# Six instead of five tiles of each middle image transposed by DMA, two of them halved on ScalarE

## The edit

A sixth tile, number 6, of each middle image is moved. Tiles 2 and 6 of the middle images are halved on ScalarE, one plane of 128 x 1024 in one instruction: tile 2 in slots 3 and 4, tile 6 in slots 6 and 7, each after that slot's exponentials. GpSimd halves tiles 0, 1, 4 and 5. Writes wait for a semaphore of their own for ScalarE's planes.

```diff
-FIRST_MOVED, MOVED, LAST_MOVED = (0, 2), (3, 2), (2, 0)
+FIRST_MOVED, MOVED, LAST_MOVED = (0, 2), (3, 3), (2, 0)
...
+BY_SCALAR = (2, 6)
+HALVED_IN = {3: (2, 0), 4: (2, 1), 6: (6, 0), 7: (6, 1)}
...
+        def halved_by_scalar(b, tile):
+            return 0 < b < STEPS - 1 and tile in BY_SCALAR
+        def halved_before(b, tile, by_scalar):
+            return len([1 for c in range(b + 1) for t in moved_tiles(c) if (c, t) < (b, tile)
+                        and halved_by_scalar(c, t) == by_scalar])
...
             def write_halves(b, tile):
                 n = moved_tile(b, tile)
-                sp.wait_ge(halves_ready, HALVE_PIECES * (n + 1))
+                if halved_by_scalar(b, tile):
+                    sp.wait_ge(scalar_halves_ready, 2 * (halved_before(b, tile, True) + 1))
+                else:
+                    sp.wait_ge(halves_ready, HALVE_PIECES * (halved_before(b, tile, False) + 1))
                 sp.dma_start(planes[n], halves[n % PLANES][:, :, :]).then_inc(halves_written[n % PLANES], 16)
...
                 def halve_if(tile):
-                    if now and tile in moved_tiles(a):
+                    if now and tile in moved_tiles(a) and not halved_by_scalar(a, tile):
                         halve(a, tile)
...
+            def halve_plane(b, tile, h):
+                if tile in moved_tiles(b) and halved_by_scalar(b, tile):
+                    n = moved_tile(b, tile)
+                    if h == 0:
+                        act.wait_ge(exp_done, TILES * b + tile + 1)
+                        wait(act, halves_written[n % PLANES], 16 * (n // PLANES))
+                    act.activation(halves[n % PLANES][:, h, :], probs[b % 2][:, tile, :].bitcast(U16)
+                                   .rearrange("p (k h) -> p h k", h=2)[:, h, :], ACT.Copy) \
+                        .then_inc(scalar_halves_ready, 1)
...
                         normalised_half(a + 1, after.source, slot - 3 - late(a))
+                    if now and slot in HALVED_IN:
+                        halve_plane(a, *HALVED_IN[slot])
```

More of the change, by code:

```diff
@@ L243, in two_blocks @@
         halves_ready = sem("halves_ready")
+        scalar_halves_ready = sem("scalar_halves_ready")
         halves_written = [sem(f"halves_written{i}") for i in range(PLANES)]
```

## The program it belongs to

```python
# x: (32, 128, 32, 32); two blocks one after the other, each on every image:
hn = group_norm(x)                         # 32 groups in the first block, 8 in the second
q, k, v = conv1x1(hn, wq, bq), conv1x1(hn, wk, bk), conv1x1(hn, wv, bv)
attn = softmax(q^T k * C ** -0.5)          # 1024 x 1024 for each image
x = x + conv1x1(v attn^T, wo, bo)
```

## Baseline

| | |
|---|---|
| time, median of 2 runs | 264.7 us (264.38 to 265.02) |
| profiled execution, its time | 263.14 us |
| its span, slowest core (cores 254.5 to 261.4) | 261.4 us |
| busy: PE, DVE | 248.3 us (95%), 223.4 us (85%) |
| busy: ACT, POOL | 174.3 us (67%), 171.4 us (66%) |
| DMA queue q1, share of 16 engines | 73.0% |
| DMA issues: planes<-halves, probs<-planes | 34 each, 4.7 and 6.4 us to landing |

### Profiler output for the unedited kernel

How to read it: one execution, slowest core, us unless ns; L and a number is a source line. 1 busy time by engine, 2 the same in 40 slices (tenths; PEclk the granted TensorE clock), 3 DMA queues, 4 the chain that set the end, 5 groups by cost and what they waited for, 6 DMA issues and landing times.

```text
span 261.4 us, 3940 instructions; the slowest of 8 cores (254.5 to 261.4 us)
## 1 busy us (share of the span) xinstructions
PE 248.3 (95%) x1257; PEld 204.6 (78%) x1257; DVE 223.4 (85%) x429; ACT 174.3 (67%) x316; POOL 171.4 (66%) x254
## 2 busy tenths in 40 slices
PE   6999999998899998999999999999899999998993
PEld 6988887785687887888887888878688877886882
DVE  2579997778799998999999999999889779988593
ACT  1237967664778748797678777875679766777350
POOL 4506934299599995999589967999399919110100
PEclk9999999999999999999999999999999999999998
DMA  6800179969955998599958987699959997763411
GB/s 137 265 0 4 80 147 136 261 157 237 165 149 182 281 202 162 199 231 207 209 117 233 285 188 145 226 177 250 208 148 285 257 206 138 263 161 74 165 45 40
DMA packets 80005, 45.88 MB, mean 176 GB/s; under 512 B 71792, under 2 KB 73328, under 8 KB 79984
## 3 DMA queue, kind: packets, MB, share of 16 engines
q1 hardware_dynamic: 79984, 45.63, 73.0%
HBM read 6.82 MB, written 20.97 MB: 106 GB/s over the span
## 4 chain that ended last, share of the span: by engine, by line
PE 41%; DMA 16%; DVE 15%; ACT 8%; issue 8%; POOL 5%; SPq 5%; POOLq 0%; DVEq 0%; ACTq 0%
DMA probs<-planes 11%; PE ps_out L956 6%; PE ps_out L958 5%; PE ps_out L957 5%; DVE ps_scores L1330 5%; PE ps_scores L1040 5%; ACT probs L863 4%; PE ps_scores L1041 4%; PE ps_scores L1043 4%; SPq L535 4%; POOL halves L659 4%; DMA planes<-halves 3%; PE ps_trans L1074 3%; DVE probs_t_low L1369 3%; PE ps_scores L929 2%
## 5 line engine op out<-in xcount | busy, mean ns | idle before, releaser
L659 POOL COPY halves<-probs 128x512 uint16<-128x512 uint16 x136 | 90.1, 708 | 5.5 <-ACT probs L863 5.5
L863 ACT ACTIVATE probs<-ps_scores,neg_max 128x1024 f32<-128x1024 f32 x62 | 69.2, 1116 | 36.4 <-DVE neg_max L1330 36.3
L1330 DVE CUSTOM_DVE_ANT_0 ps_scores<-ps_scores,row_term 128x1024 f32<-128x1024 f32 x62 | 76.0, 1226 | 4.9 <-PE ps_scores L1043 3.9
L956 PE MATMUL ps_out<-probs_t_high,v_high 128*128 128x512 f32 x124 | 54.3, 438 | 4.6 <-DVE scaled L1389 3.9
L1369 DVE TENSOR_TENSOR probs_t_low<-probs,probs_t_high 128x512 fp32r<-128x512 f32 (+1 forms) x55 | 52.0, 945 | 0.0
L1040 PE MATMUL ps_scores<-hn_s_high,g_high 128*128 128x512 f32 x122 | 49.9, 409 | 0.0
L958 PE MATMUL ps_out<-probs_t_high,v_low 128*128 128x512 f32 x124 | 48.9, 395 | 0.0
L957 PE MATMUL ps_out<-probs_t_low,v_high 128*128 128x512 f32 x124 | 48.6, 392 | 0.0
L1041 PE MATMUL ps_scores<-hn_s_low,g_high 128*128 128x512 f32 x122 | 48.0, 393 | 0.0
L838 ACT ACTIVATE probs_t_high<-probs 128x512 fp32r<-128x512 f32 (+1 forms) x55 | 39.6, 719 | 11.2 <-DMA probs<-planes 10.5
L680 POOL TENSOR_TENSOR image<-scaled,image 128x512 f32<-128x512 f32 x14 | 18.8, 1346 | 31.6 <-DVE scaled L1389 31.5
(11 more groups left out here) (164 smaller groups left out, 349.5 us busy)
## 6 DMA issues: line engine op xcount, KB each, us to landing
planes<-halves SPq DMA_DIRECT2D x34, 512.0 KB, 4.7
scale<-inverses SPq DMA_DIRECT2D x8, 512.0 KB, 4.9
image<-in_x SPq DMA_DIRECT2D x3, 512.0 KB, 7.4
out<-image SPq DMA_DIRECT2D x3, 512.0 KB, 7.0
inverses<-inv_rows SPq DMA_DIRECT2D x8, 128.0 KB
probs<-planes SPq DMA_TRANSPOSE x34, 6.4
image<-in_x SPq DMA_DIRECT2D x2, 256.0 KB, 3.6
w_raw<-in_weights SPq DMA_DIRECT2D x4, 128.0 KB, 5.5
```

Of the source, the lines that this page charges most:

```text
L659: pool.tensor_copy(halves[n % PLANES][:, :, keys], words[:, :, keys]).then_inc(halves_ready, 1)
L863: act.activation(probs[parity][:, tile, :], scores_banks(a, tile)[:, :], ACT.Exp, scale=-1.0, bias=neg_max[parity][:, tile:tile + 1], accu ...
L956: pe.matmul(ps, stationary[HIGH], moving[HIGH], start=start, stop=False)
L1330: dve.tensor_tensor_reduce(out=banks[:, :], in0=banks[:, :], in1=row_term[parity][:, tile:tile + 1].broadcast_to([P, N]), scale=-1.0, scal ...
```

## Expected

The prediction took the in-order DMA queue to bound the kernel: 6 x 3.8 = 23 us for the sixth tile's fetches and writes, less 6 for slack and catching up, gives 264.7 + 17 = 282 us, between 269 and 290.

## On the chip

Change in run time: +8.7%.

The kernel with the change took 287.1 us (median of 11 runs, 284.6 to 298.7), the kernel before 263.7 us on the same chip (median of 10); the ratio is 1.087, with a 95% interval of 1.081 to 1.093. It is slower by 8.7%.

A forecast was written before the change was run, and what follows sets the result against it.

The forecast's parts named there:

- The queue's loop gets longer by a fetch and a write: In-order DMA queue, middle images: a sixth tile starts each later image's fetches later, taking the period from 28.8 to about 32.5 us.
- 282 us, between 269 and 290: Whole kernel: predicted time and range, from 264.7 + 17 us; slower by over 2% given 0.85.
- The size of the fetch and write: DMA queue: a fetch of 3.1 to 3.4 us and a write of about 0.6, 3.8 per loop, 23 over six images.
- The 6 us taken off: Subtracted from the queue's 23 us: the first loop has some slack, and the last image, with two moved tiles, catches some up.
- ScalarE's planes of 4.4 us for each image mostly fit: ScalarE, middle images: four planes of about 1.1 us each mostly fit on an engine busy for 22.5 of 31 us.
- TensorE and the queue run at nearly the same speed before: Around a middle image before the change: queue period 28.8 us, TensorE busy 29.83 of 31 us.
- A sixth tile asks for some 5 us of DMA time: 16 DMA engines, 93% busy: some 5 us of DMA time per tile, so a sixth asks for more than the period has.
- The rival, 260 us: DMA queue: long issues only overlap other work, six waits stay, TensorE gains; no own chance, within 2% got 0.10.
- TensorE gets 6 x 1.3 us back: TensorE, in the rival case: eight fewer transposes per middle image, 0.16 us each, give back most of 6 x 1.3 us.

## Review

### Why the prediction was right, and where it was not

The 8.7% has two causes of nearly the same size. The main one is the transposing fetch of the sixth tile, on the queue that issues all DMAs in order: with that one fetch left out of each of the six middle images, and everything else of the change in place, the kernel took 274.8 us, 4.6% over the kernel before, so the fetch is worth 4.1 points, 11 us. In the change 69% of the chain of waits is the queue and its DMAs; without the fetch it is 12%. The second cause is the halving on ScalarE: with its four planes for each image and no sixth tile at all the kernel took 273.1 us, 3.9% over before, 10 us. The 0.7 points that are left, for writing the sixth tile, are inside the noise.

Point by point:

- *The queue's loop gets longer by a fetch and a write, from 28.8 to about 32.5 us, and this sets the end.* The number came out: from 29.2 to 32.7 us in the mean of eight cores. The reason holds for a part. Without the sixth fetch the period is 31.6 us, and with five tiles and ScalarE's planes 30.7, while the queue is on 1% of the chain of waits: there it follows slower engines. With the fetch it sets the pace of the later images.
- *282 us, between 269 and 290.* The measured 287.1 lies within the range and 5 us above the number.
- *The size of the fetch and write, 3.8 us for each loop, 23 us in all, less 6.* Too large. The fetch was worth 11 us in both kernels in which it was left out (with the planes on ScalarE and with all halving on GpSimd), 1.8 us for each image, and the write some 0.7%, not clear of noise. The issue times of 3.1 to 3.4 us were taken for the price, but some of the time was there already as slack: before the change the queue stood 51 us waiting for GpSimd's halves, 25 us of it at the start, and after it 24.6 us, of which 22.5 are one wait at the start. The 6 us taken off are half right: the first three middle images lost at most 0.4 us each to the fetch, but the last image doesn't catch up; from its first exponential to the end it took 50.8 us, and 46.7 without the fetch (means of eight cores).
- *ScalarE's planes of 4.4 us for each image mostly fit, since it is busy for 22.5 of 31 us.* This step failed. A plane took 1.05 us, as estimated, but the two pairs of planes, each tried alone on five tiles, cost 3.0% and 3.2%, and together 3.9%. The average of the stage hid two things. In slots 3 and 4 ScalarE has a run of copies without a gap, so the exponentials went from 2.81 and 3.35 us apart to 3.76 and 3.74. In slots 6 and 7 the plane stands in order ahead of a copy that VectorE waits for (0.90 us) before its next pass over the scores, so that slot went from 3.9 to 4.8 us although ScalarE idles in it.
- *TensorE and the queue run at nearly the same speed before.* Only half right. Writing the inverses ahead of the last two fetches, which takes the queue's wait of over 3 us for each image away, changed nothing in the kernel before (ratio 0.998). In the change the same edit took the ratio from 1.087 to 1.074, which is not clear of noise, and with all halving on GpSimd from 1.092 to 1.067. So the queue had room with five tiles that it lacks with six.
- *A sixth tile asks for some 5 us of DMA time.* Right, and it may be the better account of the fetch: the queue's DMA work went from 73.0% of 261.4 us to 78.6% of 282.0, 5.1 us for each of six tiles.
- *The rival, 260 us, if the long issues are only a queue filling up behind work that overlaps.* It did not happen, but there is something in it. With the inverses early, issuing the last two fetches took 8.7 us in the mean instead of 7.2, and the DMA engines went from 0.93 to 0.99 busy in the middle of the kernel, which fits an issue that is partly a wait for them. Order alone was worth 3 us, not clear of noise, or 7 with all halving on GpSimd, of the 20 that the waits for the inverses add up to.
- *TensorE gets 6 x 1.3 us back.* It did not matter: PE has 48 transposes fewer and is busy for 248.6 us, against 248.3. The prediction had no term for the clock. Where the late scale left PE idle for 2 us, the granted clock in the windows behind it was 0.73, 0.50 and 0.91. Full speed is 2.4 GHz and 0.50 the lower level, 1.2 GHz. By the Trainium skill, page "TensorE: Matmul & The Clock Gate", section "What's actually happening", the clock has only these two levels and falls to 1.2 GHz when the engine has been idle; the trace agrees with a window at 0.50, the 0.73 and 0.91 being windows that hold both. The clock is not the main part of the loss: the core that kept 1.000 in the change took 275.8 us, against 254.5 to 261.4 for all cores before.

So the total came out near partly by luck: the fetch and write of the sixth tile, forecast at 17 us, measured some 13, and the planes on ScalarE, priced at nothing, cost 10.

What stays open: with all six tiles halved on GpSimd and no sixth fetch the kernel also takes 274.8 us, 5.0% over before. Its trace shows VectorE slowed and the queue waiting for halves; the shares of the two were not separated. Of the fetch's 11 us, how much is its place in the order and how much its bytes is not separated either: no run moved the bytes without the order. And the chain of waits is of one core of one execution: with all six tiles halved on GpSimd, 9.2% over before, the queue and its DMAs have 30% of it, and not 69%.

### What to carry to other kernels

When tiles are moved from an engine that is full to a DMA path, price two more things than the bytes: the place of the new DMAs in an in-order queue and what stands behind them in it (here a scale that frees a bank), and who prepares the data. A longer period of the queue doesn't show that the queue is the cause, as it also follows the engines that feed it; leaving one fetch out does. A copy that goes to an engine with 27% of a stage idle is not free: read the distances of the critical instruction slot by slot, and put the copy only where a wait stands in front of that instruction and nothing urgent behind it. A DMA wait that grows elsewhere can hide in another engine's name: ScalarE's waits for fetches fell by 6 us here while TensorE's for the scale rose by 14.

### What the runs showed of the hardware

- ScalarE copies every second 16-bit word of 128 x 1024 in 1.05 us, no slower than an exponential from PSUM of the same size (1.12 us).
- A transposing fetch of 512 KB holds the issuing queue for 1.9 to 4.8 us; a plain write of 512 KB for 0.33 to 0.58 us in most cases. The queue's waits hold up everything behind them: it issued nothing for 3.1 us until the inverses had landed, and the DMA engines ran empty (0.00 busy for 2 us). By the Trainium skill, page "DMA: Bandwidth & Descriptors", section "Anatomy of one DMA — SWDGE (gpsimd) path", DMA engines do not wait on semaphores, the issuing sequencer does before it dispatches; on the SyncE queue the trace agrees, with 20.9 us in all of the queue itself waiting for inverses to land before it issues the scale.
- VectorE's subtraction of 128 x 768 with both operands in SBUF took 0.94 to 0.95 us in the kernel before where no copy of halves on GpSimd overlapped it, and 1.06 to 1.32 us where one did (12 each). With all six tiles halved on GpSimd and no sixth fetch its longest was 2.12 us and its mean 1.20 us; the mean was 1.01 us in the change, where ScalarE has two of the six.
- With the queue's wait for the inverses taken out of the change, the 16 DMA engines were busy for 0.99 of 160 us, at 221 GB/s with six tiles of each image written and fetched turned.
